# Two graph layers on eight cores: ScalarE's one-hots and fold squares at other steps, the tail in another order, and VectorE adding the rows of graph 0 and of half of graph 1

## Chip, cores and metric

One Trainium2 chip, all 8 cores, the same program on each with its own two graphs. The metric is the device time of the slowest core in microseconds. The median before is 98.99 us over 3 runs (97.64 to 99.37).

## What is computed

Sixteen graphs of N = 512 nodes with D = 128 features, H = 8 heads of 16 (two graphs per core). Layer 0 is attention over the edges with the weight of the edge as a bias, layer 1 attention whose softmax, with the given constants, picks the largest edge of each row.

```python
# layer 0
scores = einsum('bhid,bhjd->bhij', q, k) / sqrt(16) + adj[:, None] * W_e[None, :, None, None]
attn = softmax(where(adj != 0, scores, -inf));  y = (attn @ v) @ W_o.T
x1 = layernorm(x + y)
# layer 1
proj = x1 @ fc_w + fc_b                                  # 8 heads of 128
logits = leaky_relu(q(proj) + k(proj).T + (1 - adj) * -1e9, 0.01)
z = softmax(logits) @ proj @ fp_w + fp_b + x1
out = layernorm(x1 + sigmoid(z))
```

## The kernel before

**Steps.** Layer 0 runs over 32 steps (`STEPS`), one head of one half (256 rows) of one graph each: steps 0 to 15 are graph 0, 16 to 31 graph 1; four steps (`HG`) are a block q. At step s TensorE makes the scores of step s+1 into PSUM (`scores`, L748 for graph 0, L607 for graph 1, from bf16 parts that POOL splits and a DMA round trip stacks) and one quarter of the values of the block before (`values`, L774); VectorE adds the edge bias (`bias`, L1199, 128x1024) and ScalarE takes the exponential (L1050). A bias of step k waits for the scores of k, an exp for its bias, and the values of block q for all four exps of it. Engines run their own instruction streams in program order and meet at semaphores; each engine's stream is written out as one loop over slots s, with `if s == ...` for everything that is not a step. So the place of an operation in its engine's queue is chosen by hand. SLOTS = STEPS + 16 leaves slots for the tail.

**Side work.** VectorE marks missing edges (`zero_edges`, L1180), from which POOL makes the masked edges (`masks`, L1360, needed by the biases of steps 2, 8, 16 and 24), and takes the row maxima (`largest`, L1213). The maxima are turned on TensorE (L960, s = 9 and 14), copied by ScalarE (L1064), written out and read back broadcast by DMA (L669, L674); POOL subtracts them (`below_largest`, L1378) and ScalarE makes the one-hot matrix of the largest edge (L1076, at `ONEHOT_AT`). The weights of layer 1 are folded into one 128x128 matrix: TensorE's products at s = 16 to 20 (L937 to L944), ScalarE's squares and the copy `wf` at s = 21 (L1069 to L1071), and TensorE's column sums at s = 23 (L950), from which VectorE makes `bf` at s = 24 (`norm_sb`, L1318). POOL's part of the fold is FBT (L1399, L1404). All of it shares PSUM bank M_BANK[2] with the turned maxima.

**Rows.** For each half of a graph (`ROWS`, r = 0 to 3) the block's outputs are copied (OS, L1044), turned (`outputs_to_rows`, L806), normalised on VectorE (`normalise`), turned back (`normed_to_columns`, L813), copied (ONT, L1093), multiplied by W_o with x added (`project_out`), and layer-normed: `first_stats` on VectorE, `first_deviations` on POOL (VAR L1382, NM L1384, the power -0.5 L1386, L1391), and X1 on ScalarE (L1084), for r = 3 on VectorE (`first_rows`, L1248). POOL then makes XB = X1 + bf and XH = 2 X1 + 1 (`rows_plus`, L1423, L1425).

**Layer 1.** Three pieces (`PIECES`): 0 is all of graph 0, 1 and 2 the halves of graph 1. TensorE gathers X1 by the one-hots (`gather_both` at `GATHER_AT` for piece 0, `gather` for the others), ScalarE copies the columns to GT (L1102), TensorE adds XB through the identity (`rows_in`) and GT times wf (`second_sums`) in PSUM. ScalarE takes tanh(z/2) (L1106), VectorE adds XH (`second_rows`, L1258) and takes the statistics, POOL the deviations; ScalarE writes the result of piece 0 (L1112), VectorE that of 1 and 2 (`result`, L1278). SP stores each piece (L703). Beside it run checks of the data (L1120 to L1174, `bad`, `fcol`, `flags`) that choose a general path which these inputs don't take.

Of the kernel before, what the change touches and what calls it, by code (L numbers as in the profile page):

```python
# [15 lines left out]
def gnn_kernel(nc, early, late, folds, adjT, x, adj, fc_w, fc_b, out):  # L16
# [10 lines left out]
    P = 128  # L27
# [29 lines left out]
    SLOTS = STEPS + 16  # L57

    GATHER_AT = (25, 26, 28, 30)

    ONEHOT_AT = (20, 22, 24, 26)

    ctx = ExitStack()
    with ctx:
# [94 lines left out]
        XH = [sb("XH", [P, NT, D])[:], ATM[0][:, N:2 * N].rearrange("p (t d) -> p t d", t=NT)]  # L159
# [64 lines left out]
        fold_ps = sem("fold_ps")  # L224
        norm_ps = sem("norm_ps")
# [46 lines left out]
        x1_half = sem("x1_half")  # L272
        gathered = sem("gathered")
        g_cols = sem("g_cols")
        z_ps = sem("z_ps")
        z_tanh = sem("z_tanh")
# [378 lines left out]
        def fast_sync(sp):  # L655
# [53 lines left out]
        def fast_tensor(pe):  # L709
# [81 lines left out]
            def outputs_to_rows(r, g):  # L791
# [9 lines left out]
                if g == 1 and r == 3:  # L801

                    pe.wait_ge(normed, G * r + 1)
# [20 lines left out]
            def project_out(r):  # L824
# [6 lines left out]
                residual(r)  # L831

                pe.wait_ge(on_sb, r + 1)
# [29 lines left out]
            def rows_in(p, half):  # L863
# [4 lines left out]
                if p == 0:  # L868

                    pe.wait_ge(g_cols, 1)  # L870
                mm(sum_bank[p][:, rows.start * P:rows.stop * P], ident[:], flat3(XB[b][:, rows, :]), True, False)

            def second_sums(p, half):
# [3 lines left out]
                for t in rows:  # L877
                    last = mm(sum_bank[p][:, t * P:(t + 1) * P], GT[:, t * P:(t + 1) * P], wf[:], False, t == rows[-1])
# [22 lines left out]
            for s in range(SLOTS):  # L901
# [6 lines left out]
                if 0 <= q < len(BLOCKS) and not early_values:  # L908
                    values(q, (j,))
                if s == 1:  # L910

                    pe.wait_ge(late_ld, 16)
                    project_v(0, M_BANK[2], 0)
# [31 lines left out]
                if s == 23:  # L945
# [6 lines left out]
                for b, at in ((0, 9), (1, 14)):  # L952
                    if s == at:
# [4 lines left out]
                        else:  # L958
                            pe.wait_ge(max_turned, 1)
                        nc.tensor.transpose(M_BANK[2][0:NT, 0:P], MX[:, b, :, 0], ident[:]).then_inc(max_ps, 1)  # L960
                for r, (b, half, q) in enumerate(ROWS):
                    u = HG * q + 6
                    if s == (u + 1 if r < 3 else u - 2):
                        outputs_to_rows(r, 0)
                    if s == u + 1:
                        outputs_to_rows(r, 1)
                    if r == 3 and s == u:
                        rows_in(0, 0)
                    if r == 3 and s == u + 1:
                        second_sums(0, 0)  # L970
                        rows_in(0, 1)
                    if s == (u + 3 if r < 3 else u + 2):
                        normed_to_columns(r)
                    if s == (u + 5 if r < 3 else u + 3):
                        project_out(r)
                    if r == 3 and s == u + 3:
                        second_sums(0, 1)

                        pe.wait_ge(biased, STEPS + 1)
                        for p in (1, 2):  # L980
                            gather(p, PIECES[p][1][0], range(TH_))
                        rows_in(1, PIECES[1][1][0])
# [5 lines left out]
                if s == STEPS + 6:  # L988
                    for p in (1, 2):
                        for j in range(TH_, NT):  # L990
                            gather(p, PIECES[p][1][0], (j,))

                    pe.wait_ge(bad, 1)
                    mm(M_BANK[0][0:B, 0:1], checks[:], ones[:, 0:1]).then_inc(bad_ps, 1)
                    second_sums(1, PIECES[1][1][0])
                    rows_in(2, PIECES[2][1][0])
                    second_sums(2, PIECES[2][1][0])

                    pe.wait_ge(bad_col, 1)
                    mm(M_BANK[0][0:1, P:P + 2 * B + 1], fcol[:], tri[:]).then_inc(order_ps, 1)  # L1000


        def fast_scalar(act):
# [19 lines left out]

            act.wait_ge(consts, CONSTS)
# [10 lines left out]
            for s in range(SLOTS):  # L1035
                if s >= 7 and s % HG == 3 and (s - 7) // HG < len(BLOCKS):
# [7 lines left out]
                    nc.scalar.copy(OS[:, half, g, :], O_BANK[:, (q % 2) * HALF:(q % 2 + 1) * HALF]).then_inc(o_sb, 1)  # L1044
                if s < STEPS:
# [19 lines left out]
                if s == 21:  # L1065
# [4 lines left out]
                    nc.scalar.activation(fcsq[0:32, 2 * D:2 * D + H], M_BANK[2][0:32, D:D + H], ACT.Square, accum_out=sq[0:32, 1:2])  # L1070
# [7 lines left out]
                for r, (b, half, q) in enumerate(ROWS):  # L1078
                    if r < 3 and s == HG * q + 15:
# [7 lines left out]
                    if s == HG * q + (10 if r < 3 else 8):  # L1087

                        act.wait_ge(on_cols, r + 1)
                        if r:  # L1090

                            act.wait_ge(y_ps, r)
                        nc.scalar.copy(ONT[:], on_bank).then_inc(on_sb, 1)  # L1093
                for p, copy_at, tanh_at in ((0, STEPS - 1, STEPS + 5), (1, STEPS + 6, STEPS + 7), (2, STEPS + 6, STEPS + 8)):
# [449 lines left out]
```

## Time and profile before

| | before |
|---|---|
| median of 3 runs | 98.99 us (97.64 to 99.37) |
| the profiled execution's own time | 97.34 us |
| its spans, 8 cores | 93.0 to 95.5 us |
| slowest core, clock | core 6, 95.5 us, 0.933 |
| TensorE busy on core 6 | 79.9 us (84%) |
| VectorE, ScalarE, POOL busy | 67.9, 54.6, 52.9 us |

The profile shows the slowest of the cores; other cores of the same execution can be asked for as well. The span runs from the first to the last instruction of a core, and the time is that of the whole execution. A matmul's end is modelled, so that a busy TensorE is not one at its peak. The granted clock is TensorE's share of its full speed.

### The profile page before, as it was taken

To read this page: it belongs to the slowest core of one execution; us is meant where nothing else is said; L and a number is where in the kernel's file an instruction comes from. 1 tells how busy PE (TensorE), PEld (TensorE's weight loads), DVE (VectorE), ACT (ScalarE), POOL (GpSimd) and SP (SyncE) were. 2 spreads that over 40 slices of the span, in tenths; PEclk is the share of its full clock that TensorE was granted. 3 is DMA by queue.
4 is the path that set the end of the run, shared out by engine and by line. 5 is a ranking of instruction groups with operands and counts; after the bars stand their busy time and mean duration, and the time that the engine had idled before them with its cause. 6 is when DMAs were issued, how large, how long until landed. Compare 5 with 4: busy or idle time off the path is not lost.

```text
span 95.5 us, 1798 instructions; the slowest of 8 cores (93.0 to 95.5 us)
## 1 busy us (share of the span) xinstructions
PE 79.9 (84%) x632; PEld 45.7 (48%) x632; DVE 67.9 (71%) x135; ACT 54.6 (57%) x84; POOL 52.9 (55%) x69
## 2 busy tenths in 40 slices
PE   5996999999879999999997459999999979991000
PEld 5823576456335745655743343235445457780000
DVE  3735899988999999899598505743991857899500
ACT  6035478884766645984539998665786243042600
POOL 6607909988799846929989660500400522527600
PEclk9999999999999999999999965599999999999755
DMA  2979989899994579963000000000000000000070
GB/s 43 331 136 310 238 330 248 288 398 266 334 379 182 128 155 262 190 68 103 14 0 3 0 3 0 7 0 0 0 0 0 0 7 0 3 0 0 12 217 18
DMA packets 7503, 11.16 MB, mean 117 GB/s; under 512 B 440, under 2 KB 4928, under 8 KB 7488
## 3 DMA queue, kind: packets, MB, share of 16 engines
q1 hardware_dynamic: 7488, 10.98, 41.5%
q8 instruction: 7, 0.11, 0.5%
q14 instruction: 8, 0.07, 0.3%
HBM read 8.87 MB, written 2.10 MB: 115 GB/s over the span
## 4 chain that ended last, share of the span: by engine, by line
PE 24%; POOL 23%; POOLq 14%; issue 14%; ACT 9%; DMA 6%; DVE 3%; DVEq 1%; SPq 0%
POOL ATM L1360 11%; PE shared L607 8%; PE outputs L774 7%; DMA RAW<-adjT 6%; PE scores L607 4%; POOLq L1403 4%; ACT TE L1050 4%; POOLq L1385 3%; PE scores L748 3%; POOL RAW L1378 2%; POOL SPL L1370 2%; ACT X L1084 2%; POOLq L1367 2%; POOL FBT L1399 2%; POOLq L1390 2%
## 5 line engine op out<-in xcount | busy, mean ns | idle before, releaser
L1199 DVE SCALAR_TENSOR_TENSOR TE<-ATM,early_in,scores 128x1024 f32<-128x1024 f32 (+1 forms) x31 | 37.9, 1242 | 9.8 <-PE scores L607 8.6
L1050 ACT ACTIVATE TE<-TE 128x1024 f32<-128x1024 f32 (+1 forms) x33 | 33.8, 1030 | 13.0 <-DVE TE L1199 12.6
L1360 POOL TENSOR_TENSOR ATM<-RAW,ZERO 128x1024 f32<-128x1024 f32 x8 | 16.9, 2137 | 8.8 <-DVE ZERO L1180 8.8
L774 PE MATMUL outputs<-TE,V 128*32 128x256 f32 x256 | 20.7, 405 | 0.4 <-ACT TE L1050 0.4
L748 PE MATMUL scores<-QM,KF 32*128 32x256 f32 x128 | 16.8, 400 | 0.6 <-DVE TE L1199 0.6
L748 PEld LDWEIGHTS scores<-QM,KF 32*128 32x128 f32 x128 | 10.3, 184 | 5.7 <-issue 2.8
L607 PE MATMUL scores<-QK 96*128 96x256 bf16 x64 | 10.6, 291 | 0.0
L1378 POOL TENSOR_TENSOR RAW<-RAW,RM 128x1024 f32<-128x1024 f32 x4 | 9.4, 2366 | 1.9 <-DMA RM<-row_maxima 1.9
L774 PEld LDWEIGHTS outputs<-TE,V 128*32 128x32 f32 x256 | 5.4, 110 | 9.5 <-issue 5.8
L1382 POOL TENSOR_SCALAR VAR<-MV 128x2 f32<-128x2 f32 (+1 forms) x7 | 1.5, 215 | 13.3 <-DVE MV L1239 11.2
L607 PEld LDWEIGHTS scores<-QK 96*128 96x128 bf16 x64 | 6.1, 104 | 5.1 <-issue 3.8
L1044 ACT COPY OS<-outputs 128x256 f32<-128x256 f32 x8 | 3.0, 369 | 7.3 <-PE outputs L774 7.3
L1386 POOL TENSOR_TENSOR RS<-VAR,mhalf 128x2 f32<-128x2 f32 (+1 forms) x7 | 5.3, 750 | 1.0
L1213 DVE MAX8 MX<-A 128x8 f32<-128x512 f32 x8 | 5.5, 686 | 0.0
L1423 POOL TENSOR_TENSOR KF<-X,bf 128x256 f32<-128x256 f32 x2 | 1.5, 736 | 7.0 <-ACT X L1084 5.5
L607 PE MATMUL shared<-RAW,X 128*128 128x512 f32 x8 | 5.1, 723 | 0.1
L1076 ACT ACTIVATE RAW<-RAW,ones 128x1024 f32<-128x1024 f32 x4 | 4.5, 1135 | 0.0
L1180 DVE TENSOR_SCALAR ZERO<-RAW 128x1024 bf16<-128x1024 f32 x4 | 3.7, 929 | 0.6 <-DMA RAW<-adjT 0.6
L607 PE MATMUL shared<-late_in,ONT 128*128 128x128 f32 x16 | 3.1, 328 | 1.1 <-ACT ONT L1093 1.0
L607 PE MATMUL scores<-RAW,X 128*128 128x256 f32 x16 | 3.9, 386 | 0.0
L607 PE MATMUL scores<-TE 128*128 128x128 f32 x12 | 2.9, 434 | 1.0 <-DVE TE L1500 1.0
L1084 ACT ACTIVATE X<-shared,NM,RS 128x128 f32<-128x128 f32 x6 | 2.4, 458 | 2.3 <-POOL NM L1391 2.3
(140 smaller groups left out, 111.1 us busy)
## 6 DMA issues: line engine op xcount, KB each, us to landing
RAW<-adjT SPq DMA_DIRECT2D x4, 512.0 KB, 10.3
A<-adj SPq DMA_DIRECT2D x2, 1024.0 KB, 16.0
QK<-qk_parts SPq DMA_DIRECT2D x4, 384.0 KB, 5.2
fold_in<-folds SPq DMA_DIRECT2D x2, 512.0 KB, 15.4
qk_parts<-SPL SPq DMA_DIRECT2D x2, 384.0 KB, 4.7
late_in<-late SPq DMA_DIRECT2D x1, 597.0 KB, 8.7
XR<-x SPq DMA_DIRECT2D x2, 256.0 KB, 17.2
qk_parts<-SPL SPq DMA_DIRECT2D x2, 256.0 KB, 5.2
```

The source lines that it names most:

```text
L607: return nc.tensor.matmul(o, l, r, start=start, stop=stop)
L748: last = nc.tensor.matmul(o, KF[at:at + 32, j * P:(j + 1) * P], QM[G * turned + g][at:at + 32, columns(half)], start=k >= PLAIN, stop=True ...
L774: last = nc.tensor.matmul(o[32 * c:32 * c + 32, :], V[b][:, j, HEADS[g * HG + c], :], TE[(HG * q + c) % RING][:, j * HALF:(j + 1) * HALF], ...
L1050: nc.scalar.activation(TE[s % RING][:, e * n:(e + 1) * n], TE[s % RING][:, e * n:(e + 1) * n], ACT.Exp).then_inc(exped, 1)
L1076: nc.scalar.activation(RAW[b][:, half, :], RAW[b][:, half, :], ACT.Relu, bias=ones[:, 0:1], scale=STEEP).then_inc(onehot, 1)
L1084: last = nc.scalar.activation(X1[b][:, i, :], y_bank[:, t * P:(t + 1) * P], ACT.Identity, bias=NM[:, 0, i:i + 1], scale=RS[:, 0, i:i + 1])
L1199: nc.vector.scalar_tensor_tensor(TE[k % RING][:, e * n:(e + 1) * n], edges, we[:, h:h + 1], S_PS[k % 2][:].rearrange("p e n -> p (e n)")[: ...
L1213: nc.vector.max(MX[:, b, t, :], A[b][:, t, :]).then_inc(maxed, 1)
L1360: G_.tensor_tensor(ATM[b][:, at:at + NT * HALF], RAW[b][:, half, :], ZERO[b][:, half, :], (ALU.add, ALU.subtract)[sign]).then_inc(masked_p ...
L1378: G_.tensor_tensor(e, e, RM[b][:, columns(half)].rearrange("p (o n) -> p o n", o=1).to_broadcast([P, NT, HALF]), ALU.subtract).then_inc(le ...
L1386: last = G_.tensor_tensor(RS[:, layer, tiles_], VAR[:, layer, tiles_], mhalf[:, 0:tiles_.stop - tiles_.start], ALU.pow)
L1403: pool.drain()
```

## The change

ScalarE: the one-hots move from slots 20, 22, 24, 26 to 18, 20, 25, 28; the squares of the fold from 21 to 12 (TensorE's products for them from 20 to 11, its bank wait with them); wf is copied at 20, after its own semaphore; ONT is copied ahead of the exp of its slot; X1 of r = 0, 1, 2 at 19, 26, 33 instead of 19, 27, 35. TensorE: gathers at 24, 26, 28, 31 instead of 25, 26, 28, 30, the column sums at 22, project_out of r = 2 at 30 instead of 31, the values of the last blocks in another order, and the tail as one list. VectorE: zero_edges of graph 1 and its maxima one slot later, bf at 23, stats of r = 2 at 31. XH and its additions on POOL are gone: U is now 2 X1 + tanh in one instruction, without the +1, which a layer norm takes away. For pieces 0 and 1 TensorE no longer adds XB; VectorE adds it to the PSUM sums (`sums_with_rows`) before the tanh. For r = 3 and pieces 1 and 2 VAR is computed on VectorE. On POOL first_deviations(0) goes ahead of below_largest(0,1). SP stores the pieces in the order 0, 1, 2 instead of 1, 0, 2.

```diff
-    SLOTS = STEPS + 16
-    GATHER_AT = (25, 26, 28, 30)
-    ONEHOT_AT = (20, 22, 24, 26)
+    GATHER_AT = (24, 26, 28, 31)
+    ONEHOT_AT = (18, 20, 25, 28)
+    STATS_AT = (17, 25, 31)
+    X1_AT = (19, 26, 33)
+    PROJECT_AT = (15, 23, 30)
...
-            for p in (1, 0, 2):
+            for p in range(len(PIECES)):
                 b = PIECES[p][0]
...
-                    last = mm(sum_bank[p][:, t * P:(t + 1) * P], GT[:, t * P:(t + 1) * P], wf[:], False, t == rows[-1])
+                    last = mm(sum_bank[p][:, t * P:(t + 1) * P], GT[:, t * P:(t + 1) * P], wf[:], p < 2,
+                              p < 2 or t == rows[-1])
...
-                if 0 <= q < len(BLOCKS) and not early_values:
+                if 0 <= q < len(BLOCKS) and not early_values and s not in (GATHER_AT[0], STEPS - 1):
                     values(q, (j,))
+                if s == STEPS - 2:
+                    values(q, (j + 1,))
+                if s == STEPS + 3:
+
+                    outputs_to_rows(3, 0)
+                    outputs_to_rows(3, 1)
+                    second_sums(0, 0)
+                    second_sums(0, 1)
+                    normed_to_columns(3)
+                    bank_for_y(3)
+                    residual(3)
+                    project_out(3)
+
+
+                    pe.wait_ge(biased, STEPS + 1)
+                    for p in (1, 2):
+                        gather(p, PIECES[p][1][0], range(TH_))
+                    for p in (1, 2):
+                        for j in range(TH_, NT):
+                            gather(p, PIECES[p][1][0], (j,))
+                    second_sums(1, PIECES[1][1][0])
+                    rows_in(2, PIECES[2][1][0])
+                    second_sums(2, PIECES[2][1][0])
...
-                if s == 16:
-
+                if s == 11:
 
                     pe.wait_ge(fold_ld, 16)
-                    pe.wait_ge(max_turned, 2)
-                if 16 <= s < 20:
-                    for h in range((s - 16) * H // 4, (s - 16) * H // 4 + H // 4):
-                        mm(M_BANK[2][:, 0:D], fcT[:, h, :], fpw[:, h, :], h == 0, h == H - 1)
-                if s == 20:
+                    pe.wait_ge(max_turned, 1)
                     mm(M_BANK[2][0:32, D:D + H], qkpad, fcbT)
...
-                if s == 21:
+                if s == 12:
 
                     act.wait_ge(fold_ps, 1)
                     act.wait_ge(cleared_sq, 1)
...
+                if s == 20:
+
+                    act.wait_ge(wf_ps, 1)
                     nc.scalar.copy(wf[:], M_BANK[2][:, 0:D]).then_inc(fold_sb, 1)
...
+            tanh_of(0)
+            gathered_columns(1)
+            gathered_columns(2)
+            tanh_of(1)
+            tanh_of(2)
...
+            def sums_with_rows(p):
+                b, halves = PIECES[p]
+                rows = piece_tiles(p)
+                cols = slice(rows.start * P, rows.stop * P)
+
+                dve.wait_ge(z_ps, p + 1)
+                dve.wait_ge(x1_bf, 2 * b + halves[-1] + 1)
+                nc.vector.tensor_tensor(flat3(TH[b][:, rows, :]), sum_bank[p][:, cols], flat3(XB[b][:, rows, :]),
+                                        ALU.add).then_inc(z_rows, 1)
...
-                nc.vector.tensor_tensor(flat3(U[b][:, rows, :]), flat3(TH[b][:, rows, :]), flat3(XH[b][:, rows, :]),
-                                        ALU.add).then_inc(u_sb, 1)
-                second_stats(p)
+                if b == 0:
+
+                    dve.wait_ge(x1_sb, 2)
+                nc.vector.scalar_tensor_tensor(flat3(U[b][:, rows, :]), flat3(X1[b][:, rows, :]), 2.0,
+                                               flat3(TH[b][:, rows, :]), ALU.mult, ALU.add).then_inc(u_sb, 1)
...
-                if s == 7:
+                if s == 8:
                     zero_edges(1, 0)
-                if s == 13:
+                if s == 14:
                     zero_edges(1, 1)
...
+            gaps_reached(dve)
+            gaps_needed(dve)
+            normalise(3, range(G))
+            gaps_met(dve)
+            weights_and_sums(dve)
+            first_stats(3)
+            sums_with_rows(0)
+            first_rows(3)
+            second_rows(0)
+            second_stats(0)
+            check_sums(dve)
+            sums_with_rows(1)
+            for p in (1, 2):
+                second_rows(p)
+                second_stats(p)
+
+            dve.wait_ge(bad_ps, 1)
+            nc.vector.tensor_scalar(fcol[:], M_BANK[0][0:B, 0:1], 0.5, None, ALU.is_ge).then_inc(bad_col, 1)
+            result(1)
+
+            dve.wait_ge(order_ps, 1)
+            nc.vector.tensor_copy(flags[:], M_BANK[0][0:1, P:P + 2 * B + 1]).then_inc(flagged, 1)
+            result(2)
...
-                G_.tensor_scalar(flat3(XH[b][:, rows, :]), flat3(X1[b][:, rows, :]), 2.0, 1.0, ALU.mult,
-                                 ALU.add).then_inc(x1_half, 1)
...
             below_largest(0, 0)
+            first_deviations(0)
             below_largest(0, 1)
-            first_deviations(0)
             below_largest(1, 0)
             below_largest(1, 1)
```

## Rows read from the trace of the kernel before

**Rows 1.** Table of cores: span of each and its mean granted clock.
```profile
core 4: 95.3 us, clock 0.957
core 5: 95.0 us, clock 0.962
core 6: 95.5 us, clock 0.933
```

**Rows 2.** Stretches of core 6: length, five busy times, granted clock, DMA share, GB/s.
```profile
56.00:59.00 3.00, 2.97 (x16) 1.61 (x16) 0.75 (x1) 3.00 (x4) 1.01 (x3) 0.50 0.01 3
```

**Rows 3.** Timeline, core 6, TensorE: start, duration, engine, line, operation, idle before.
```profile
53.87 0.46 PE L607 MATMUL shared<-FBT,ones 128*128 128x128 f32 x2 [1.86 <-ACT wf L1071]
...
56.03 1.22 PE L607 MATMUL shared<-late_in,ONT 128*128 128x128 f32 x4 [1.04 <-ACT ONT L1093]
...
62.57 0.60 PE L607 MATMUL scores<-QK 96*128 96x256 bf16 x4
```

**Rows 4.** Timeline, core 5, TensorE, the same stretch.
```profile
48.47 0.60 PE L941 MATMUL shared<-fold_in,late_in 128*32 128x256 f32 x5
...
53.15 0.46 PE L607 MATMUL shared<-FBT,ones 128*128 128x128 f32 x2 [0.61 <-ACT wf L1071]
...
55.30 0.71 PE L607 MATMUL shared<-late_in,ONT 128*128 128x128 f32 x4 [1.04 <-ACT ONT L1093]
...
59.17 0.60 PE L607 MATMUL scores<-QK 96*128 96x256 bf16 x4
```

**Rows 5.** Timeline, core 5, ScalarE, the same stretch.
```profile
52.26 0.37 ACT L1069 ACTIVATE fcsq<-shared 128x256 f32<-128x256 f32 x1
...
52.77 0.24 ACT L1071 COPY wf<-shared 128x128 f32<-128x128 f32 x1
...
54.91 0.34 ACT L1093 COPY ONT<-shared 128x256 f32<-128x256 f32 x1
```

**Rows 6.** Timeline, core 5, VectorE: zero_edges(1,0) and zero_edges(1,1).
```profile
24.46 1.64 DVE L1180 TENSOR_SCALAR ZERO<-RAW 128x1024 bf16<-128x1024 f32 x1
...
36.50 0.69 DVE L1180 TENSOR_SCALAR ZERO<-RAW 128x1024 bf16<-128x1024 f32 x1
```

**Rows 7.** Timeline, core 5, POOL: last masks, below_largest of graph 0, first deviations.
```profile
37.27 4.24 POOL L1360 TENSOR_TENSOR ATM<-RAW,ZERO 128x1024 f32<-128x1024 f32 x2 [2.11 <-DVE ZERO L1180]
42.17 4.70 POOL L1378 TENSOR_TENSOR RAW<-RAW,RM 128x1024 f32<-128x1024 f32 x2 [0.66 <-DMA RM<-row_maxima]
...
48.40 0.20 POOL L1391 TENSOR_TENSOR NM<-NM,RS 128x2 f32<-128x2 f32 x1
```

**Rows 8.** Timeline, core 5, TensorE, around the last values.
```profile
72.21 0.70 PE L607 MATMUL shared<-KF,ident 128*128 128x256 f32 x2
72.84 0.64 PE L774 MATMUL outputs<-TE,V 128*32 128x256 f32 x8
73.97 0.44 PE L806 MATMUL shared<-ident,OS 128*128 128x128 f32 x2 [0.49 <-ACT OS L1044]
```

**Rows 9.** Timeline, core 5, all engines, from X1 of r = 3.
```profile
77.96 0.70 POOL L1386 TENSOR_TENSOR RS<-VAR,mhalf 128x2 f32<-128x2 f32 x1
...
78.69 0.73 DVE L1248 TENSOR_SCALAR X<-shared,MV,RS 128x128 f32<-128x128 f32 x2 [0.28 <-POOL RS L1386]
...
79.50 0.72 POOL L1423 TENSOR_TENSOR ATM<-X,bf 128x256 f32<-128x256 f32 x1 [0.84 <-DVE X L1248]
79.62 0.62 DVE L1172 TENSOR_TENSOR checks<-checks,fine 128x2 f32<-128x2 f32 x1
...
80.52 0.68 DVE L1258 TENSOR_TENSOR QM<-QM,XH 128x512 f32<-128x512 f32 x1
```

**Rows 10.** Timeline, core 5, all engines, the results and their stores.
```profile
84.67 1.65 ACT L1112 ACTIVATE QM<-QM,NM,RS 128x128 f32<-128x128 f32 x4 [1.47 <-POOL NM L1391]
...
85.67 0.60 DVE L1278 TENSOR_SCALAR QM<-ATM,MV,RS 128x128 f32<-128x128 f32 x2 [0.72 <-POOL RS L1386]
...
86.30 4.37 SPq L703 DMA_DIRECT2D out<-QM  x3
86.69 0.60 DVE L1278 TENSOR_SCALAR QM<-ATM,MV,RS 128x128 f32<-128x128 f32 x2 [0.41 <-POOL RS L1386]
```

**Rows 11.** The line of the stores, core 5: issue durations and starts.
```profile
L703 SPq DMA_DIRECT2D out<-QM x3: 400/1528/2352, 86.3 to 88.3; - x3
```

**Rows 12.** The same on core 6.
```profile
L703 SPq DMA_DIRECT2D out<-QM x3: 400/506/1178, 89.7 to 90.7; - x3
```

More of the change, by code:

```diff
@@ L900, in fast_tensor @@
             scores(0)
-            for s in range(SLOTS):
+            for s in range(STEPS + HG):
                 q, j = divmod(s - HG, HG)
@@ L944, in fast_tensor @@
                     last.then_inc(fold_ps, 1)
-                if s == 23:
+                if s == 16:
+                    pe.wait_ge(max_turned, 2)
+                if 16 <= s < 20:
+                    for h in range((s - 16) * H // 4, (s - 16) * H // 4 + H // 4):
+                        last = mm(M_BANK[2][:, 0:D], fcT[:, h, :], fpw[:, h, :], h == 0, h == H - 1)
+                    if s == 19:
+                        last.then_inc(wf_ps, 1)
+                if s == 22:
                     pe.wait_ge(fcb_sum, 1)
@@ L987, in fast_tensor @@
                     gather_both(GATHER_AT.index(s))
[L988 to L1000, printed above, removed]
+                if s == GATHER_AT[0]:
+                    values(q, (j,))
         def fast_scalar(act):
@@ L1044, in fast_scalar @@
                     nc.scalar.copy(OS[:, half, g, :], O_BANK[:, (q % 2) * HALF:(q % 2 + 1) * HALF]).then_inc(o_sb, 1)
+                for r, (b, half, q) in enumerate(ROWS):
+                    if s == HG * q + (10 if r < 3 else 8):
+                        act.wait_ge(on_cols, r + 1)
+                        if r:
+                            act.wait_ge(y_ps, r)
+                        nc.scalar.copy(ONT[:], on_bank).then_inc(on_sb, 1)
                 if s < STEPS:
@@ L1077, in fast_scalar @@
                                          scale=STEEP).then_inc(onehot, 1)
-                for r, (b, half, q) in enumerate(ROWS):
-                    if r < 3 and s == HG * q + 15:
+                for r, (b, half, q) in enumerate(ROWS[:3]):
+                    if s == X1_AT[r]:
                         act.wait_ge(y_rs, r + 1)
@@ L1220, in normalise @@
                 nc.vector.reciprocal(RD[:, b, half, g, :, :], o_view[:, g, :, :, HD]).then_inc(recip, n)
-                if r and groups[0] == 0:
+                if r:
                     dve.wait_ge(on_cols, r)
@@ L1239, in first_stats @@
                     last = nc.vector.bn_aggr(MV[:, 0, half * TH_ + t, :], ST[:, 0, half * TH_ + t, :])
+                if r == 3:
+                    dve.drain()
+                    last = nc.vector.tensor_scalar(VAR[:, 0, tiles_of(half)], MV[:, 0, tiles_of(half), 1], EPS, None, ALU.add)
                 last.then_inc(y_mv, 1)
@@ L1270, in second_stats @@
                     last = nc.vector.bn_aggr(MV[:, 1 + b, t, :], ST[:, 1 + b, t, :])
+                if p:
+                    dve.drain()
+                    last = nc.vector.tensor_scalar(VAR[:, 1 + b, rows], MV[:, 1 + b, rows, 1], 4 * EPS, None, ALU.add)
                 last.then_inc(u_mv, 1)
@@ L1297, in fast_vector @@
             keep_queries(1)
-            for s in range(SLOTS):
-                if s < STEPS:
-                    bias(s)
+            for s in range(STEPS):
+                bias(s)
                 if s == 2:
                     zero_edges(0, 1)
-                if s == 7:
+                if s == 8:
                     zero_edges(1, 0)
-                if s == 13:
+                if s == 14:
                     zero_edges(1, 1)
@@ L1338, in fast_vector @@
-                if s == STEPS + 7:
-                    second_rows(0)
-                    dve.wait_ge(bad_ps, 1)
-                    nc.vector.tensor_scalar(fcol[:], M_BANK[0][0:B, 0:1], 0.5, None, ALU.is_ge).then_inc(bad_col, 1)
-                    for p in range(1, len(PIECES)):
-                        second_rows(p)
-                    dve.wait_ge(order_ps, 1)
-                    nc.vector.tensor_copy(flags[:], M_BANK[0][0:1, P:P + 2 * B + 1]).then_inc(flagged, 1)
-                    result(1)
-                    result(2)
+            gaps_reached(dve)
```

118 lines of the change are left out of this document (46 added, 72 removed).

## Prediction

> **What bounds the kernel now.** I read the table of cores first. Core 6 is the slowest and has a lower mean granted clock, but core 4, at an ordinary clock, ends only 0.2 us earlier, core 5 another 0.3 [rows 1]. So two things make the end, and an edit that helps one alone gains little. The stretches of core 6 and TensorE's timeline show the first: after waits of 1.86 us for the copy to wf and 1.04 us for ONT the granted clock is 0.50 (1.2 of 2.4 GHz) from 56 to 62 us [rows 2, 3]. On core 5 the same waits are 0.61 and 1.04 us, and its matmuls keep their speed [rows 4]. The second is the stores: core 6's last result begins to be issued at 90.7 and its span ends at 95.5; core 5 has its last result at 86.69 + 0.60 = 87.3 and ends at 95.0, 7.7 us later. Its three output issues last 4.37 us, with a longest of 2.35 where core 6's longest is 1.18 [rows 9 to 12]. Cores that store together seem to pay for it.
>
> The stall comes from ScalarE, which runs in program order: at steps 20 to 23 one-hots, fold squares, wf and exps stand ahead of ONT, and TensorE needs wf and ONT at step 23 [rows 4, 5]. From there to the last values (73.4, just ahead of the last OS) TensorE has practically no gap. It is the bound of that stretch: VectorE, at 1.2 us per step, waits there for scores.
>
> **The change, part by part** (times of core 5, whose clock stays up).
>
> *Fold.* Its tiled matmuls and the small one (0.59 us) leave step 20 for step 11 [rows 4]; the squares (0.51 us from 52.26 to 52.77) leave ScalarE's step 21 for 12, and wf is copied at 20 [rows 5]. TensorE is not idle at step 11, so 0.6 us come back there, less about 0.3 since the bias of step 8 no longer stands behind zero_edges(1,0). That operation took 1.64 us where its like took 0.69 [rows 6]: POOL was busy beside it. A step later POOL is idle, waiting for its result: 0.69. The fold weights were queued ahead of A of graph 1, whose maxima are taken before this time, so their wait is covered. TensorE: -0.6 at step 20, +0.3 net at 11.
>
> *Edges and POOL.* The masks of graph 1 start some 1.6 us later; the wait of 2.11 us ahead of the last two masks swallows that. zero_edges(1,1) ends near 38.7 instead of 37.2, these masks at 42.95, and below_largest(0,0) starts there instead of at 42.17: 0.8 us late only, for it had waited 0.66 for the row of maxima [rows 6, 7]. Two of these take 4.70, so it ends at 45.3. first_deviations(0) now follows at once and takes 48.60 - 46.87 = 1.7: ready at 47.0 instead of 48.6 [rows 7].
>
> *ScalarE.* exp(18) ends at 45.8. One-hot (0,0), now at step 18, 1.04 us, needs 45.3: no wait. With OS (0.27) exp(19) ends at 48.1, X1(0) at 48.85, wf at 49.95 instead of 52.9, one-hot (0,1) at 51.0, exp(21) at 52.0 and ONT, now ahead of its exp, at 52.25 instead of 55.2 [rows 5]. TensorE would want exp(19) at 48.4, exp(23) (54.5) at 55.2, wf near 51, ONT near 53. **Both waits go: 0.61 + 1.04 = 1.65 us.** The one-hots at 25 and 28 leave exp(27) ready at 60.95 for values wanted at 61.05, the thinnest place.
>
> *TensorE to the last values.* The gathers keep their number. Two XB products of graph 0 go to VectorE; one, 0.63 us (72.21 to 72.84), stood ahead of the last values. outputs_to_rows(3,0), about 0.37 us, moves into the 0.49 us wait for the last OS [rows 8]. Sum: 1.65 + 0.6 - 0.3 + 0.63 + 0.37 = **2.95 us**; the last values end at 70.4.
>
> *Tail.* OS, rows, normalise, ONT, y is the same chain; the VAR step (0.2 us on POOL) returns as one of about 0.2 on VectorE. sums_with_rows(0), nearest to the 0.68 us addition of the same width, fits beside POOL's 0.70 us power. From X1(3) VectorE is the path, 8.6 us before (78.69 to 87.29) [rows 9, 10]. Now: X 0.7, U 0.68, statistics 1.24, checks 0.6 (1.18 before, stretched by POOL, see below), sum of piece 1 about 0.42, its tanh with hand-over 0.45, twice U 0.43, statistics 0.73 and VAR 0.2, fcol 0.05, result 0.6, flags 0.1, result 0.6: 8.16. The waits for POOL ahead of the two results (0.72 and 0.41) are gone, for piece 0 no longer fills POOL's queue then [rows 10]. **0.45 us.** TensorE's products of piece 1 and the checks leaving its queue only keep it ahead. Bounds: 0.5 less if the checks stay slow; the new U by scalar_tensor_tensor over two SBUF inputs is not in the trace, between the 0.43 or 0.68 of the addition it replaces and 0.64 per 512 columns of a bias; I take the addition.
>
> One row speaks against that: TENSOR_TENSOR of 2 columns, both inputs in SBUF, took 0.62 us and ended with POOL's 0.72 us addition [rows 9]. The Trainium skill (GPSIMD Engine Reference, Specifications) says that POOL shares its SBUF interfaces with VectorE, with contention for instructions with two SBUF inputs. By that rule the new U of piece 0, which starts together with rows_plus(3), could wait 0.7 us, and the sum of the change would be that much less; by the row alone, one small operation was hit, and the addition at 80.52 was not. The next terms stand without it.
>
> *Outputs.* Piece 0's result by ScalarE was ready (84.67 + 1.65) when piece 1's was (85.67 + 0.60), and SP's first issue began at 86.30 [rows 10]. Now piece 0's statistics no longer stand behind the checks (79.42 to 80.52) [rows 9]: it is ready about 1.1 us ahead of piece 1 and is first in SP's queue. Where three issues are drawn out to 4.37 us an earlier start is the gain: **1.1 us**, with bounds 0 (piece 2 is the limit, as on core 6) and 2.9 (7.7 less 4.8: the crowd disperses).
>
> **Sum.** 2.95 + 0.45 + 1.1 = 4.5 us: core 4 goes from 95.3 to 90.8. Core 6 gains 2.95 + 0.45, 1.25 us more of waiting, and the slow clock: from the y product to the first scores after the next gather it took 56.03 to 62.57, core 5 55.30 to 59.17, 2.67 us less [rows 3, 4]. It falls to 88.2 and is no longer the slowest. So the slowest span goes from 95.5 to 90.8 and the profiled execution's 97.34 to **92.6**. The median before, 98.99, is 1.7% above the profiled one; at the same ratio the forecast is **94.2 us**.
>
> **The rivals.**
> (a) The clock falls again on one core. For it: slack is 0.3 us at exp(19) and 0.1 at exp(27), small gaps add up, and the tail waits in pieces. Against it: core 5 kept its clock through 0.61 and 1.04 us [rows 4]. Then 92.6 + 2.7 = 95.3, by ratio 96.9. The Trainium skill (TensorE: Matmul & The Clock Gate, HAM oscillation) says that repeated waits between groups of matmuls can bring the slow clock back each time; the rows agree for one long stall, and no row shows it for short ones.
> (b) ScalarE becomes the bound from step 18 to 28. Its work for steps 16 to 31 is about 24 us against TensorE's 27. Every hand-over that slips lands on the other: 0.15 us for 16 steps is 2.4: 95.0, by ratio 96.6.
> (c) Slower. One-hot (0,0) at step 18 now stands before exp(19) and waits for POOL, which waits for a later zero_edges(1,1) and for the DMA of row maxima. What exceeds 0.3 us of slack is lost one for one by ScalarE, then TensorE and VectorE, and a stall beyond 2 us would bring back the slow clock. To end 2% above before it must cost 4.7 + 2 = 6.7 us, 2.7 of it the clock: less_max 1 at 45.3 + 0.3 + 4.0 = 49.6. Then 99.3 profiled, 101.0. Only the DMA could do that, and its row was there at 42.17 on core 5 [rows 7].
> (d) Nothing of it shows at the end, since all cores crowd their stores still more: the 1.1 us fall away and the stores stretch by 1 more: 94.7, by ratio 96.3.
>
> **How the numbers follow.** Forecast 0.50, (a) 0.17, (b) 0.12, (d) 0.10, (c) 0.06, and 0.05 for a crowd that disperses: 1.8 us better, 90.8, by ratio 92.3. The range reaches from 1 us below that, for runs in which the slow clock cost more than in the profiled one, to (a) with half a microsecond on it: 91.2 to 97.4. About 2% is what a measurement of this kernel can tell from no change, so below 97.0 is faster: forecast, crowd dispersed, (b), (d), half of (a), less some doubt of so long a walk, 0.80; within 2% 0.14; slower 0.06.
>
> **What would show it.** Right: no wait of TensorE for wf or ONT, full clock from 50 to 70 us on all cores, zero_edges(1,0) at 0.69, last values near 70.4 on a core like 5, OUT of piece 0 issued first. Wrong: ScalarE waiting for less_max at step 18, values waiting for exp at steps 20 or 28, U of piece 0 at 1.4 us, or spans that end 8 us behind the last result.

## The result, and the profile after

The changed kernel takes 102.56 us (median of 10 runs, 101.45 to 105.42) against 98.2 us (10 runs, 96.2 to 99.37) for the kernel before on the same chip: a ratio of 1.050, 95% interval 1.035 to 1.065. It is slower: each of its ten runs takes longer than each of the ten of before. The forecast was 94.2 us.

The table of cores says where to look. Two cores have a low mean clock and decide; the other six (89.4 to 92.6 us) end 2.9 to 6.1 us ahead of the slowest core of before [rows 1].

```profile
core 2: 99.0 us, clock 0.872
...
core 4: 91.4 us, clock 0.959
core 5: 89.4 us, clock 0.970
...
core 7: 99.6 us, clock 0.860
```

The head of the page (core 7), with the granted clock in 40 slices of 2.5 us:

```profile
span 99.6 us, 1778 instructions; the slowest of 8 cores (89.4 to 99.6 us)
...
PE 85.7 (86%) x626; PEld 48.3 (48%) x626; DVE 67.4 (68%) x138; ACT 54.3 (54%) x84; POOL 51.1 (51%) x62
...
PEclk9999999999996555555579999999999999999555
```

The clock falls to half early, from about 31 to 51 us, a stretch in which it had been full before. The next fence has three stretches of core 7, then the same three of core 5 (length; busy times of TensorE, weight loads, VectorE, ScalarE, POOL with instruction counts; granted clock; DMA share; GB/s):

```profile
32.00:38.00 6.00, 6.00 (x38) 2.94 (x32) 3.75 (x6) 2.86 (x6) 5.35 (x5) 0.50 0.92 192
38.00:44.00 6.00, 6.00 (x34) 2.50 (x30) 3.59 (x5) 1.44 (x5) 0.00 (x0) 0.50 0.69 111
44.00:50.00 6.00, 6.00 (x32) 2.99 (x32) 2.14 (x3) 2.80 (x5) 5.42 (x3) 0.50 0.00 0
...
32.00:38.00 6.00, 6.00 (x61) 3.27 (x59) 5.90 (x9) 4.00 (x9) 4.85 (x5) 1.00 0.79 190
38.00:44.00 6.00, 6.00 (x62) 3.31 (x58) 5.47 (x10) 4.40 (x7) 4.81 (x3) 1.00 0.83 123
44.00:50.00 6.00, 6.00 (x62) 3.81 (x64) 4.67 (x6) 5.13 (x8) 5.57 (x7) 1.00 0.20 44
```

TensorE is busy all of the time on both, but gets through 104 matmuls on core 7 and 185 on core 5. Half the clock, not a wait, is what costs: from the values that follow TensorE's wait of 0.36 us (in the timeline below) to the last values, cores 2 and 7 take 53.3 and 53.4 us and each of the other six 44.0. I call a core fallen when its mean clock is below 0.9. In every run of the changed kernel whose cores were recorded (14), one to five of the eight cores fell (mean clock 0.84 to 0.88), not always the same ones, and the slowest core sets the time.

What came just ahead of the fall is a pause. TensorE's timeline of core 5 and, as the last two rows, of core 7 (start, duration, instruction, in brackets the idle time before it and what ended it):

```profile
24.49 1.16 PE L753 MATMUL scores<-QM,KF 32*128 32x256 f32 x16
26.01 0.64 PE L779 MATMUL outputs<-TE,V 128*32 128x256 f32 x8 [0.36 <-ACT TE L1086]
27.67 1.13 PE L753 MATMUL scores<-QM,KF 32*128 32x256 f32 x8 [1.02 <-DVE TE L1225]
...
28.19 1.13 PE L753 MATMUL scores<-QM,KF 32*128 32x256 f32 x8 [1.02 <-DVE TE L1225]
...
31.34 1.94 PE L779 MATMUL outputs<-TE,V 128*32 128x256 f32 x16
```

The same place in the kernel before, core 5:

```profile
26.34 0.64 PE L774 MATMUL outputs<-TE,V 128*32 128x256 f32 x8 [0.36 <-ACT TE L1050]
27.57 1.13 PE L748 MATMUL scores<-QM,KF 32*128 32x256 f32 x8 [0.59 <-DVE TE L1199]
```

So two waits of 0.36 and 0.59 us became 0.36 and 1.02, on every core. All eight cores have the longer pause; some keep their clock behind it and some don't. VectorE, core 5, first three rows after, last two before:

```profile
22.93 1.28 DVE L1225 SCALAR_TENSOR_TENSOR TE<-ATM,early_in,scores 128x1024 f32<-128x1024 f32 x1 [0.39 <-PE scores L753]
26.34 1.28 DVE L1225 SCALAR_TENSOR_TENSOR TE<-ATM,early_in,scores 128x1024 f32<-128x1024 f32 x1 [2.12 <-PE scores L753]
27.53 0.68 DVE L1206 TENSOR_SCALAR ZERO<-RAW 128x1024 bf16<-128x1024 f32 x1
...
23.26 1.28 DVE L1199 SCALAR_TENSOR_TENSOR TE<-ATM,early_in,scores 128x1024 f32<-128x1024 f32 x1 [0.39 <-PE scores L748]
...
26.24 2.47 DVE L1199 SCALAR_TENSOR_TENSOR TE<-ATM,early_in,scores 128x1024 f32<-128x1024 f32 x2
```

Bias(7) and bias(8) are the rows at 22.93 and 26.34 (before: 23.26 and 26.24). In the kernel before, zero_edges(1,0) filled the gap between them (24.46 to 26.10, [rows 6]). There was little to win by taking it away: the scores of step 8, in the group of 16 at 24.49, end at 25.65, 2.72 us after bias(7) began (the same before), and zero_edges(1,0) ended 2.84 us after. With it gone VectorE idles 2.12 us there, and bias(8) begins not earlier but 3.41 us after bias(7) instead of 2.98. The trace names those same scores as its releaser, but the scores are not what is late. VectorE's sequencer, which hands the instructions to the engine, has a wait instruction for them and behind it a register operation of the bias's own line. Core 5, the two after, then the two before (durations in ns, start in us):

```profile
L1224 DVEq EVENT_SEMAPHORE  x1: 50/50/50, 25.7 to 25.7; - x1
L1225 DVEq FUSED_REGOPS  x1: 77/77/77, 26.2 to 26.2; - x1
...
L1198 DVEq EVENT_SEMAPHORE  x1: 50/50/50, 26.0 to 26.0; - x1
L1199 DVEq FUSED_REGOPS  x1: 77/77/77, 26.1 to 26.1; - x1
```

The wait instruction ends 2.79 us after bias(7) began in both kernels; the register operation starts 0.06 us behind it in the kernel before and 0.48 us behind it in the changed one. TensorE's scores of step 10 wait for bias(8), and that is the 0.43 us by which the pause grew.

The Trainium skill (TensorE: Matmul & The Clock Gate, HAM oscillation) says that repeated waits between groups of matmuls can bring the slow clock back; the waits in its example are for DMAs and last some 3 to 5 us. On the cores that fell the trace agrees that waits came first, but 0.36 and 1.02 us were enough here, and the measurement decides.

On a core that keeps its clock the waits for wf and ONT are gone, as forecast. Apart from the two kernels with the longer pause, seven runs below (four of the kernel before, three of variants) have one to four cores at a mean clock of 0.75 to 0.88 and take 102.6 to 110.6 us, for a reason that no profile caught.

### The profile page after: what moved, and what is told of

It reads as the page before. It is cut to its first block, busy times and chain, and to the rows that moved or that the text cites. A ratio compares the mean times of both kernels' runs of the same rounds, so it can differ in the third digit from the quotient of the medians.

```text
span 99.6 us, 1778 instructions; the slowest of 8 cores (89.4 to 99.6 us)
## 1 busy us (share of the span) xinstructions
PE 85.7 (86%) x626; PEld 48.3 (48%) x626; DVE 67.4 (68%) x138; ACT 54.3 (54%) x84; POOL 51.1 (51%) x62
## 4 chain that ended last, share of the span: by engine, by line
PE 56%; issue 15%; DVE 12%; ACT 5%; POOL 3%; DVEq 1%; POOLq 1%; ACTq 0%
PE scores L753 20%; PE shared L612 13%; PE outputs L779 12%; PE scores L612 8%; DVE TE L1225 6%; POOL RS L1426 2%; ACT TE L1086 1%; ACT X L1124 1%; DVE ST L1307 1%; PE shared L808 1%; ACT RAW L1116 1%; PE shared L965 1%; DVE ATM L1299 1%; POOLq L1430 1%; POOL KF L1463 1%
## 5 line engine op out<-in xcount | busy, mean ns | idle before, releaser
L779 PE MATMUL outputs<-TE,V 128*32 128x256 f32 x256 | 22.1, 435 | 0.4 <-ACT TE L1086 0.4
L753 PE MATMUL scores<-QM,KF 32*128 32x256 f32 x128 | 20.8, 472 | 1.2 <-DVE TE L1225 1.0
L753 PEld LDWEIGHTS scores<-QM,KF 32*128 32x128 f32 x128 | 12.4, 218 | 7.9 <-DVE TE L1225 3.2
L779 PEld LDWEIGHTS outputs<-TE,V 128*32 128x32 f32 x256 | 5.9, 115 | 10.9 <-ACT TE L1086 5.0
L1423 POOL TENSOR_SCALAR VAR<-MV 128x2 f32<-128x2 f32 (+1 forms) x4 | 0.8, 193 | 12.9 <-DVE MV L1265 12.1
L612 PE MATMUL shared<-RAW,X 128*128 128x512 f32 x8 | 4.3, 619 | 0.0
L612 PE MATMUL shared<-early_in 128*64 128x512 f32 (+2 forms) x8 | 3.9, 733 | 0.0
L808 PE MATMUL shared<-ident,OS 128*128 128x128 f32 x16 | 3.2, 320 | 0.7 <-ACT OS L1072 0.7
L1225 DVE SCALAR_TENSOR_TENSOR TE<-RAW,early_in,scores 128x1024 f32<-128x1024 f32 x2 | 2.6, 1280 | 1.7 <-PE scores L753 1.7
L1080 ACT COPY ONT<-shared 128x256 f32<-128x256 f32 x4 | 1.5, 368 | 4.1 <-PE shared L815 4.1
```

Of the source, the lines that this page charges most:

```text
L612: return nc.tensor.matmul(o, l, r, start=start, stop=stop)
L753: last = nc.tensor.matmul(o, KF[at:at + 32, j * P:(j + 1) * P], QM[G * turned + g][at:at + 32, columns(half)], start=k >= PLAIN, stop=True ...
L779: last = nc.tensor.matmul(o[32 * c:32 * c + 32, :], V[b][:, j, HEADS[g * HG + c], :], TE[(HG * q + c) % RING][:, j * HALF:(j + 1) * HALF], ...
L808: last = nc.tensor.transpose(M_BANK[0][:, c:c + P], OS[:, half, g, t * P:(t + 1) * P], ident[:])
L1225: nc.vector.scalar_tensor_tensor(TE[k % RING][:, e * n:(e + 1) * n], edges, we[:, h:h + 1], S_PS[k % 2][:].rearrange("p e n -> p (e n)")[: ...
```

## Experiments

### Undo the one move

```diff
-                if s == 8:
+                if s == 7:
                     zero_edges(1, 0)
```

> The changed kernel with zero_edges(1,0) back at step 7, nothing else undone. Theory I (the placement of this one 0.6 us operation opens a wait of TensorE of 1.02 us ahead of the scores of step 10, where before it was 0.59, and the granted clock falls there to 0.50 on some of the eight cores): the wait is 0.6 us again, every core keeps its full clock from 26 to 50 us, spans 89 to 93 us on all cores, time 92 to 95 us. Rival II (the clock falls for the load of the changed middle or the fold matmuls at step 11, not for this wait): two to five cores still fall to 0.50 near 29 us or a little later, time 101 to 105 us as for the changed kernel. Cost of going back: zero_edges takes 1.64 us again, but behind scores of two steps, so 0 to 0.3 us.

Measured: 93.49 us (92.95 to 94.16) against 98.05 (one run of seven 103.49), ratio 0.960, interval 0.945 to 0.975. The spans are 88.9 to 91.5 us and all clocks 0.962 or higher. Page of its slowest core, core 5, and TensorE there:

```profile
PEclk9999999999999999999999999999999999999555
...
28.37 0.64 PE L779 MATMUL outputs<-TE,V 128*32 128x256 f32 x8 [0.36 <-ACT TE L1086]
29.60 1.13 PE L753 MATMUL scores<-QM,KF 32*128 32x256 f32 x8 [0.59 <-DVE TE L1225]
```

One number moved back turns 5% slower into 4% faster: some 9 us hang on the place of a 0.7 us instruction on an engine that isn't the bound.

### That move alone in the kernel before

```diff
-                if s == 7:
+                if s == 8:
                     zero_edges(1, 0)
```

> The kernel before with zero_edges(1,0) at step 8 instead of 7, nothing else. Theory I: TensorE waits about 1.0 us ahead of the scores of step 10, some cores fall to 0.50 near 29 us and hold it some 16 us, time 104 to 109 us (98 plus what the fall costs, 7 to 10). Rival II: no fall near 29 us, time 98 us, at most 0.3 more.

Measured: 105.11 us (102.51 to 105.8, 6 runs) against 98.05. Two to four cores fall in every run. Its table of cores and TensorE of core 5:

```profile
core 4: 99.8 us, clock 0.877
core 5: 103.0 us, clock 0.864
...
core 7: 94.4 us, clock 0.962
...
28.48 0.70 PE L748 MATMUL scores<-QM,KF 32*128 32x256 f32 x4 [1.01 <-DVE TE L1199]
```

The move is enough by itself; nothing else of the change is needed for the fall.

### Is it the pause, or the later masks?

Moving zero_edges does two things: TensorE's pause grows, and POOL's masks of graph 1 begin about 2 us later. This kernel keeps the move and fills the pause: four matmuls whose result nobody reads, into a bank that is free then (their output isn't part of the computation).

```diff
+                if s == 8:
+                    pe.wait_ge(k_high, 1)
+                    for _ in range(4):
+                        mm(M_BANK[1][:, 0:P], ident[:], ident[:])
```

> The changed kernel with four more 128x128 matmuls of the identity on itself, written to a bank that nothing reads, behind the values of step 8: they fill about 0.9 us of TensorE's 1.02 us wait and change no result. Theory I in its narrow form (it is TensorE's own pause that matters): no core falls, time 92 to 95 us though zero_edges(1,0) stays at step 8. Rival III (something else that the move does, to VectorE, POOL or the DMAs, lowers the clock): still two or more cores at 0.50 from near 29 us, 101 to 105 us.

```profile
26.62 0.64 PE L779 MATMUL outputs<-TE,V 128*32 128x256 f32 x8 [0.36 <-ACT TE L1091]
27.19 1.16 PE L612 MATMUL shared<-ident 128*128 128x128 f32 x8
28.28 1.13 PE L753 MATMUL scores<-QM,KF 32*128 32x256 f32 x8
```

Measured: 94.24 us (93.07 to 94.46) against 98.05, ratio 0.964 (0.948 to 0.980), all clocks 0.957 to 0.973. zero_edges(1,0) and the masks are still late, bias(8) still begins 3.40 us after bias(7), and no core falls. So the pause of TensorE is the cause. From the values behind the 0.36 us wait to the last values every core takes 44.0 us, as the cores that kept their clock did after the change, and 43.6 with the operation at step 7: the late bias(8) costs its 0.43 us, and the later masks nothing that shows.

With two of the four matmuls, about half of the pause stays:

> The changed kernel (zero_edges(1,0) at step 8) with two instead of four extra matmuls behind the values of step 8: about 0.55 us of TensorE's 1.02 us wait is filled, 0.5 us is left, as much as the kernel before leaves (0.59). If the length of the pause decides: no core falls, time as e3_fill, 93 to 95 us. If any pause behind zero_edges at step 8 is enough, some cores fall, above 100 us.

```profile
26.66 0.71 PE L612 MATMUL shared<-ident 128*128 128x128 f32 x4
27.74 1.13 PE L753 MATMUL scores<-QM,KF 32*128 32x256 f32 x8 [0.37 <-DVE TE L1230]
```

Measured: 94.22 us (93.27 to 94.83) against 96.57 (another chip), ratio 0.983 (0.972 to 0.994), clocks 0.958 to 0.972. No core fell in four runs. So behind the same wait of 0.36 us a pause of 0.37 left all clocks up, as 0.59 did in the undo; with 1.02 some core fell in every run.

### What the parts are worth once the clock stays up

All kernels from here on have zero_edges(1,0) at step 7. First X1 of r = 2, which after the change stands ahead of the last OS on ScalarE, back at slot 35:

```diff
-    X1_AT = (19, 26, 33)
+    X1_AT = (19, 26, 35)
```

> As e1_zero7, and X1 of r = 2 back from slot 33 to 35, that is behind the last OS copy on ScalarE. In the changed kernel it waited 1.15 us for POOL and ended at 70.66 on core 5, and the last OS began only then, 0.6 us after the last values. If the last OS is on the path (theory): OS 0.5 us earlier, rows_plus(2) later but not needed for 5 us, time 0.3 to 0.5 us below e1_zero7. Rival: the tail is set elsewhere, no difference.

Measured: 93.24 us (93.0 to 94.05) against 98.05, ratio 0.959 (0.945 to 0.974). The wait of 0.66 us for the last OS is gone, and from the last values to the last result every core takes 14.0 us instead of 14.5, so the last OS was on the path. The median is only 0.25 us below that with slot 33, which is within the scatter.

One-hots and gathers at their old places:

```diff
-    GATHER_AT = (24, 26, 28, 31)
-    ONEHOT_AT = (18, 20, 25, 28)
-    X1_AT = (19, 26, 33)
+    GATHER_AT = (25, 26, 28, 30)
+    ONEHOT_AT = (20, 22, 24, 26)
+    X1_AT = (19, 27, 35)
```

> e1_zero7 with the one-hots (slots 20, 22, 24, 26), the gathers (25, 26, 28, 30) and X1 of r = 1, 2 (27, 35) back at the steps of the kernel before; the fold, ONT ahead of its exp and the tail stay changed. Theory of the prediction (the gain of the middle comes from ScalarE's order: wf and ONT early): both waits of TensorE at step 23 stay away, since fold and ONT stay, but one-hot (0,1) at 22 stands before exp(23) and the gathers come late: 0 to 1.5 us above e1_zero7, 93.5 to 95. Rival (the one-hots' places carry the gain): the whole 1.65 us and more come back, 95 to 97.

Measured: 93.95 us (93.78 to 94.33) against 96.57, ratio 0.979 (0.970 to 0.989). The waits for wf and ONT don't come back; a new one appears:

```profile
55.45 0.64 PE L779 MATMUL outputs<-TE,V 128*32 128x256 f32 x8 [0.65 <-ACT TE L1086]
```

The stretch to the last values takes 44.5 us on every core instead of 43.6, so the places of one-hots and gathers are worth 0.85 us. (X1 of r = 2 at slot 35 gives 0.55 of it back in the tail.) Ratios of different chips can't be compared to a per cent: before took 98.05 us on the chip of the first experiments and 96.57 on this one.

The fold's squares, products and copy at their old places (edit: the matmuls of s = 11 to 20, the squares of 12 and wf of 20 to 21, column sums to 23, bf to 24):

> e1_zero7 with the fold's squares, their matmuls, the copy to wf and the column sums back at the steps of before (20, 21, 23, bf at 24); one-hots, ONT and tail stay changed. Theory: ScalarE reaches wf only after exp(21), one-hot (0,1) being at 20 now, near 52.6 us, and TensorE waits for it at step 23, 0.3 to 1 us; ONT, ahead of its exp, costs nothing. 0.3 to 1.5 us above e1_zero7. Rival: the fold's place is worth nothing without the one-hots, equal to e1_zero7 within 0.3 us.

Measured: 94.08 us (93.22 to 94.17, and one run of 108.16) against 96.57, ratio 0.975 (0.959 to 0.990). The 0.3 to 1 us that I expected TensorE to wait for wf did not come; the stretch to the last values is 43.64 us against 43.61. Beside the moved one-hots the fold's new place is worth nothing, as the rival had it. Each of the two moves alone frees ScalarE in time for wf.

SP's old order of the stores:

```diff
-            for p in range(len(PIECES)):
+            for p in (1, 0, 2):
```

> e1_zero7 with SP storing the pieces in the order 1, 0, 2 as before. The prediction's term: piece 0 first in the queue was to be worth up to 1.1 us where the issues of all cores crowd (then 94.5), and 0 if piece 2 is the limit (93.5). The profile of the changed kernel has issues of 0.39 us each and no crowd, so I now expect 0 to 0.5 us more.

Measured: 93.89 us (92.87 to 94.53) against 96.57, ratio 0.974 (0.961 to 0.987). The order is worth nothing that can be measured: the spans end 5.3 to 5.6 us after the last result, and 5.0 to 5.9 with the new order in the first experiment. The three issues follow each other back to back here and still last only 0.40, 0.47 and 0.54 us.

Last, the two halves of the change apart, and the best version again, on one chip. The middle alone is the kernel before with fold, one-hots, ONT, X1, gathers and first_deviations as changed. The other, the tail alone, is the changed kernel with fold, one-hots, ONT, X1 and gathers as before; the tail, VectorE's additions and the store order stay, and so do the new places of first_deviations(0), of zero_edges(1,1) with the maxima, and of stats and project_out of r = 2.

> The kernel before with the middle of the change alone: fold squares at 11 and 12, wf at 20, column sums at 22, ONT ahead of its exp, one-hots at 18, 20, 25, 28, X1 at 19, 26, 33, gathers at 24, 26, 28, 31, first_deviations(0) ahead of below_largest(0,1); zero_edges(1,0) stays at step 7, and the tail is that of before. Theory A (the waits for wf and ONT are what the middle is worth, as my sum said): TensorE loses 0.61 + 1.04 and some 0.3 us, the last values end 1.9 us earlier than in the kernel before, and the time is 0.98 of before; the three stores still crowd. Theory B (undoing one part of the middle cost under 1 us, because ScalarE's queue gives elsewhere what it takes here): 0.99 to 1.00. No fall of the clock near 30 us by either, since TensorE's waits there stay 0.36 and 0.59 us.

> The changed kernel with zero_edges(1,0) back at step 7 and the middle as before (fold at 20 and 21, wf at 21, column sums at 23, one-hots at 20, 22, 24, 26, X1 at 19, 27, 35, gathers at 25, 26, 28, 30, ONT behind its exp): what stays is the tail, XB of graph 0 on VectorE and no XH. Theory A: the waits for wf and ONT are back (0.61 and 1.04 us on a core at full clock, and a fall of the clock to 0.50 at 56 us on one core or another), so about 0.98 of before, 1.9 us above the full change with zero_edges at 7, more where a core falls. Theory B: 0.97, as the two single undos had it (0.975 and 0.979), since almost all of the gain is the tail's and the products that left TensorE.

> The best version so far (the changed kernel with zero_edges(1,0) at step 7 and X1(2) at slot 35) beside the two halves on one chip. By either theory 0.96 to 0.975 of before. Where the gains of the two halves add up to its gain, middle and tail are independent; where they add up to less, each half leaves a wait that the other half uncovers.

Measured: before 96.29 us (95.65 to 109.84; three of its seven runs 102.6 and more). Middle alone 95.99 (94.14 to 110.6; two of five 109 and more, the others 94.14, 94.27, 95.99). Tail alone 94.24 (92.69 to 94.48). Both 92.45 (91.84 to 93.74), ratio 0.960 (0.948 to 0.973). Without the runs over 102 us the medians are 95.99, 94.27, 94.24 and 92.45: the halves bring 1.7 and 1.75 us, and both 3.5. That is theory A's time, but each median rests on three or four runs, and the runs of the three changed kernels scatter by 1.8 to 1.9 us, so that it isn't shown that the halves add up. Cores differ mostly at the start: in the profile of the last kernel bias(7) begins at 22.4 to 25.7 us on the eight cores, and from there to the last result each takes 60.7. Theory A's waits came back in part only: with the tail alone no core waits for wf, each waits 0.8 us for ONT instead of 1.04, and none falls. Where the gain lies is shown by core 5: from the values after the 0.36 us wait to the end of the last values it takes 47.1 us before, 45.0 with the middle, 44.7 with the tail and 43.6 with both. So in this stretch the two overlap by 1.0 us. What differs between the kernels behind it is, above all, the stores. The line of the stores (minimum, median and longest issue in ns, first and last start), middle alone and then tail alone:

```profile
L707 SPq DMA_DIRECT2D out<-QM x3: 401/1589/1985, 83.9 to 86.4; - x3
...
L708 SPq DMA_DIRECT2D out<-QM x3: 372/389/401, 82.3 to 84.6; - x3
```

With the old tail an issue still lasts up to 1.99 us and the span ends 7.2 us after the last result; with the new one every issue is 0.4 us and the span ends 5.0 us after it.

## Why the prediction was wrong, step by step

**The step that failed** is the one of the fold part that reads "less about 0.3 since the bias of step 8 no longer stands behind zero_edges(1,0)". I had the operation's two durations right (1.64 beside POOL, 0.69 alone; it took 0.68), but never looked at what bias(8) waits for besides. It also needs the scores of step 8, and zero_edges(1,0) ran in that very wait: moved, it could free 0.1 us at most. In place of -0.3 us the row shows bias(8) 0.43 us later and TensorE's wait at 1.02 instead of 0.59. By itself that is 0.7 us in a sum of 4.5. Its price came by the clock: 9.3 us on each of the two cores that fell in the profile, set off by a pause that my list of waits (wf, ONT) didn't hold at all, though TensorE's timeline of the kernel before has it, with 0.59 us.

**Rival (a)** had the mechanism, but in the wrong stretch (X1 and exp of steps 19 and 27), on one core, and at 2.7 us, the price of one short fall before [rows 2, 3]. The fall here lasts some 20 us. I wrote that core 5 had kept its clock through 0.61 and 1.04 us [rows 4], and that no row showed a fall for short waits. Core 1 of the same execution, which rows 1 leave out (95.4 us, mean clock 0.936), shows one:

```profile
52.86 0.46 PE L607 MATMUL shared<-FBT,ones 128*128 128x128 f32 x2 [0.66 <-ACT wf L1071]
55.02 0.71 PE L607 MATMUL shared<-late_in,ONT 128*128 128x128 f32 x4 [1.04 <-ACT ONT L1093]
...
56.00:59.00 3.00, 3.00 (x22) 0.84 (x20) 2.43 (x6) 3.00 (x4) 0.52 (x3) 0.50 0.00 0
```

Its waits were 0.66 and 1.04 us, and the granted clock was 0.50 behind them; core 4 kept its clock through 0.83 and 1.04. After the change it was the same: core 5 kept its clock while cores 2 and 7 lost it. A core that keeps its clock through a pause says little about eight cores and ten runs. The range, 91.2 to 97.4 (its lower end is 91.3 by its own working), ended where the price of the short fall ended.

**The fold and ScalarE** came as forecast, on core 5:

```profile
46.14 1.13 ACT L1116 ACTIVATE RAW<-RAW,ones 128x1024 f32<-128x1024 f32 x1
...
48.39 0.79 ACT L1124 ACTIVATE X<-shared,NM,RS 128x128 f32<-128x128 f32 x2
...
50.02 0.26 ACT L1111 COPY wf<-shared 128x128 f32<-128x128 f32 x1
...
52.16 0.37 ACT L1080 COPY ONT<-shared 128x256 f32<-128x256 f32 x1
```

X1(0) was forecast to end at 48.85 (ends 49.18), wf at 49.95 (50.28), ONT at 52.25 (52.53), each some 0.3 us late, and 0.6 counted from bias(7), which began 0.33 us earlier than before. TensorE has no wait for either; the one-hot of step 18 waits for nothing, so rival (c) didn't happen, and no exp makes values wait, so (b) didn't either. The masks shift cost 1.2 us at below_largest(0,0) (43.42 instead of 42.17, forecast 42.95), all covered. The middle alone gains 2.15 us to the last values on core 5, where the two waits and 0.3 us made 1.95. But the undos show that its parts don't add up: with the fold back no wait returns, with one-hots and gathers back another appears, of 0.65 us.

**TensorE to the last values.** They ended at 70.04, forecast 70.4. From the values behind the 0.36 us wait it is 44.0 us, 3.1 less than before where 2.95 was forecast (3.5 less with zero_edges at step 7):

```profile
68.11 1.93 PE L779 MATMUL outputs<-TE,V 128*32 128x256 f32 x32
...
71.08 0.44 PE L808 MATMUL shared<-ident,OS 128*128 128x128 f32 x2 [0.66 <-ACT OS L1072]
```

**The tail** was mis-sized by 1.1 us. From the end of the last values to that of the last result it took 13.8 us before and takes 14.5, where 13.4 was forecast. Half a microsecond is X1(2), which moved ahead of the last OS on ScalarE and waits there for POOL:

```profile
69.96 0.81 ACT L1124 ACTIVATE X<-shared,NM,RS 128x128 f32<-128x128 f32 x2 [1.15 <-POOL NM L1431]
70.66 0.38 ACT L1072 COPY OS<-outputs 128x256 f32<-128x256 f32 x1
```

With slot 35 the stretch is 14.0. From X1(3) on it takes 8.5 us (76.02 to 84.55) where 8.16 was forecast and 8.6 had been: the wait for POOL ahead of the last result didn't quite go, it is 0.27 [rows 10]. The new addition and POOL beside it, and the last result:

```profile
76.67 0.68 DVE L1299 SCALAR_TENSOR_TENSOR QM<-X,QM 128x512 f32<-128x512 f32 x1
76.83 1.11 POOL L1463 TENSOR_TENSOR ATM<-X,bf 128x256 f32<-128x256 f32 x1 [0.84 <-DVE X L1277]
...
83.95 0.60 DVE L1321 TENSOR_SCALAR QM<-ATM,MV,RS 128x128 f32<-128x128 f32 x2 [0.27 <-POOL RS L1426]
```

The U of piece 0 took the 0.68 us that I had taken from the addition. It was POOL that paid: its addition took 1.11 us instead of 0.72 [rows 9]. The Trainium skill (GPSIMD Engine Reference, Specifications) says that POOL shares its SBUF interfaces with VectorE and contends with VectorE instructions that have two inputs there, as this U has; the trace agrees, at no cost to the end here.

**The outputs** were mis-sized the other way. The span ends 4.9 us after the last result on core 5 instead of 7.7 (4.8 to 5.7 on all cores instead of 4.7 to 8.2). That is a gain near the 2.9 us of my upper bound, not 1.1:

```profile
L708 SPq DMA_DIRECT2D out<-QM x3: 372/388/401, 82.4 to 84.6; - x3
```

It came with the tail (5.0 with the tail alone, 7.2 with the middle alone), not with the order of the pieces (5.6 with the old order). Nor is it that a core's issues stand apart in time, for with the old order they follow each other at once and last 0.54 us at most. What in the tail keeps the issues short was not settled, and rival (d) fell.

So with zero_edges(1,0) at step 7 the sum nearly comes out, 4.6 us less than before (93.49 against 98.05) where 4.8 was forecast, and that is luck in part, since its terms missed: the tail by 1.1 us to the bad, the outputs by 1.8 and the stretch to the last values by 0.6 to the good. And the kernel as it was changed is 5% slower by a term that stood in the sum at a gain of 0.3.

## To carry to other kernels

Before moving an instruction out of a gap of an engine that isn't the bound, ask what else the next instruction waits for: here the gap was a wait for scores, the instruction in it was free, and one slot later it wasn't. List every pause of TensorE, not only those that the change aims at, with what each edit does to its length; where a pause of half a microsecond grows to one amid dense matmuls, look at the granted clock of all cores over many runs, for the slowest one decides. A few matmuls without use in such a pause are a cheap test, and here also a cheap cure.

## What I had not expected of the hardware

- 0.43 us more of waiting in one place (0.36 and 1.02 instead of 0.36 and 0.59 us) took the clock of one to five cores from 1.00 to 0.50, in the profiles for 20.5 us on five of the six fallen cores and 17.1 on the sixth, though TensorE was busy without a gap through all of it. Both kernels with that pause had fallen cores in every run whose cores were recorded (14 and 6). Of the kernels without it eight had none in 32 such runs; that of before had some in 4 of 21, the middle alone in 2 of 5 and the old fold in 1 of 4. What set those off is open. So is why, of cores with the same pauses, some fall and some don't.
- VectorE's sequencer was late. Freed of zero_edges(1,0), VectorE began bias(8) 0.43 us later than when it came straight from that operation, with the scores ahead of it at the same distance. On all eight cores bias(8) begins 3.39 to 3.41 us after bias(7) in the four kernels with the operation at step 8, and 2.97 to 2.98 in the nine with it at step 7. The wait instruction ends 2.79 us after bias(7) began in all of them; what differs is the time from there to the register operation, 0.47 to 0.49 us against 0.06. What the sequencer does in it stays open.
- A store's issue lasted up to 2.4 us on SP before [rows 11] and 0.4 us after on all cores, with the same bytes. What drew the issues out stays open.
